# A two-layer decoder on one core: new orders for the attention and the state-space stage, and two places for the first group's scores

## The chip, the cores and the metric

The kernel runs on one core of one Trainium2 chip. The metric is device time in microseconds, the median of repeated runs. The program is written for five engines with semaphores between them: PE (matrix multiply, with PEld for its weight loads), DVE (vector), ACT (scalar), POOL (GpSimd) and SP, which here issues most of the DMAs.

## The reference, cut to what matters

Six sublayers, each with a LayerNorm ahead of it and a residual sum, on x of 32 sequences of 128 tokens and width 128:

```python
x = x + attn0(ln(x))        # 16 heads of width 8, grouped projections
x = x + xattn0(ctx, ln(x))  # 8 heads of width 16 on a masked context of width 256
x = x + moe(ln(x))          # gate, two experts of eight one after the other, LayerNorm
x = x + ssd(ln(x))          # in-projection, convolution of 4 taps, chunked state space, gate, out-projection
x = x + depool(ln(x), ctx)  # patch context gathered by running counts, plus a projection
x = x + ffn(ln(x))          # low-rank feed-forward with GELU
```

In `attn0` the scores are taken twice: once as q k^T for the row maxima, once transposed, from which the exponentials come.

## The kernel before

The 32 sequences are worked in eight groups of four (`NG` = 8, `G` = 4), so a tile is 128 partitions by 512 columns. There are three stages. The attention stage runs from the start to about 560 us, the expert stage to about 708 us, and the last stage (state space, depooling, feed-forward) from there to the end.

In the first and the last stage the work of a group is cut into lanes, and each lane into steps. A lane is a Python generator per engine that yields after each step, and a step is what an engine does for it between two yields (often nothing). `ordered` gives every step of group g the time g times the period plus the step's number in a table, sorts all of them, and `follow` calls the lanes in that order. So the tables `ORDER_A` and `ORDER_C` set in what order each engine issues its instructions, and nothing else: engines go through their own row strictly in order, and what they wait for is said by semaphores. Both tables are the same for all engines.

Steps are named here by lane, number and, behind a point, group. The lanes of the attention stage: Q is the norm, the q, k and v projections of the first attention and the splitting of q and k into bf16 terms that go out to memory and back; S holds the eight score units for the maxima (S0 to S7: 8 matmuls of L1803 on PE, then `maxima` L1247 on DVE), the splitting of the maxima (S8, L1255 to L1259 on DVE), their turning on PE (S9, L1743) and the copy NM on ACT (S10, L1010). P is the second scores (L1803 and L1834), the exponentials (ACT L1002), the products with the values (L1755, L1758), the division on DVE (P10, `attended`, L1269 and L1273) and the projection with the residual sum X1. K is the context (K1: PE L1866, DVE L1326 and L1333; K3: L1873). L and R are the same as S and P for the cross attention (scores L1903, turning of the maxima L9 at L1743, second scores R0 to R3 at L1926 and L1929). G is the gate of the experts: G3 the logits (PE L1962, DVE `top`), G4 the rank matmuls (PE L1969 to L1974, ACT `lex`), G5 their reading on DVE (L1422 to L1438, `run` at L1431 among them). `s_pair` (banks 0 and 1 of PSUM) holds the scores for the maxima, `p_pair` (banks 2 and 3) those for the exponentials, `one` and `two` (banks 6 and 7) everything small.

The lanes of the last stage: L is the norm of the expert output, its scaling `tg` (POOL L893), the sum X3 (DVE L1556), its norm, the turning (PE L1736), the small projections (PE L2038, L2049; DVE `dtr` L1566), the convolutions (PE L2043) and z (PE L2061), and the chain of `dt` on DVE and ACT (L12). M is the state space: M0 turns xs and makes Gm; then for each of four sequences R on POOL (L908), a segment matmul on PE (L2090), EX on ACT (L1148), M on DVE (L1612) and the y matmuls (L2100); then Y and Yz (DVE L1620, L1625), their squares (ACT L1156), and M7, the out matmuls (PE L2108, L2112). D is the depooling: D0 (DVE `lf` L1647, PE L2121; POOL `cr`), D1 (DVE `cu`, `bi`, `OH` at L1654 to L1662; PE L2124), D2 (PE L2129, DVE `bnd`), D3 (PE L2135, DVE `sel`). N is the projection of the depooled sum and the feed-forward (N6: PE L2162 and DVE `Pt`; N7: four matmuls L2170 with the GELUs ACT L1205; N8: PE L2175 and DVE `Qt`; N9: PE L2181 and DVE X6).

## Time and profile before

| | us |
|---|---|
| median of three runs | 1155.48 |
| lowest and highest run | 1153.07, 1155.78 |
| the profiled execution, time | 1158.17 |
| its span in the trace | 1156.4 |
| TensorE's mean granted clock in it | 0.821 |

The profiled execution took 1.8 us more than its span, and 2.7 us more than the median of the runs. Every row below is of that one execution.
### The profile page before, as it was taken

Reading aid. Unit: us, or ns where it says so; the run is one execution under the profiler, and the core shown is the slowest. Engines: PE = TensorE matmul, PEld = TensorE weight load, DVE = VectorE, ACT = ScalarE, POOL = GpSimd, SP = SyncE. Lnnn points to the kernel's source line nnn. Section 1 sums busy time; section 2 is a strip of 40 time slices with the busy share of each in tenths; the row PEclk is TensorE's granted clock in tenths of the full one; section 3 lists DMA queues with packets and bytes.
Section 4 is the critical chain, followed back from the end, with each engine's and each line's share of the span. In section 5 each row is a group of like instructions: output and inputs, shape, how many; then the busy total and the mean of one; then the engine's idle time right before and its main releaser. Section 6 shows DMA issues by size and latency. Waiting matters only on the chain.

```text
span 1156.4 us, 20795 instructions
## 1 busy us (share of the span) xinstructions
PE 867.4 (75%) x7280; PEld 565.4 (49%) x7280; DVE 620.0 (54%) x1935; ACT 461.0 (40%) x905; POOL 408.2 (35%) x534
## 2 busy tenths in 40 slices
PE   2365998989898989865187682787978888787875
PEld 1123565656564656554076571353644545364442
DVE  1325576777777666442778373347364653736441
ACT  2032334444344424211054352446555454654531
POOL 4783031505051313221268584223233231423310
PEclk8577989999999969866599796777878888787875
DMA  6512140413131300200443341000010110000000
GB/s 215 151 46 102 51 134 26 136 51 111 47 103 56 93 6 7 66 10 1 131 127 103 109 139 40 0 28 28 1 37 1 37 37 1 29 1 28 9 10 10
DMA packets 56087, 66.98 MB, mean 58 GB/s; under 512 B 8302, under 2 KB 48499, under 8 KB 54192
## 3 DMA queue, kind: packets, MB, share of 16 engines
q1 hardware_dynamic: 51392, 55.35, 16.1%
q0 software_dynamic: 4592, 10.30, 2.6%
q8 instruction: 60, 0.98, 0.4%
q14 instruction: 43, 0.35, 0.1%
HBM read 40.59 MB, written 26.55 MB: 58 GB/s over the span
## 4 chain that ended last, share of the span: by engine, by line
PE 57%; DVE 16%; issue 9%; POOL 7%; ACT 6%; DMA 4%; SPq 1%; POOLq 0%; ACTq 0%; DVEq 0%
PE banks L2043 5%; PE banks L1755 5%; PE banks L1758 4%; PE banks L1803 4%; PE banks L1834 3%; PE banks L2090 3%; DVE mx L1247 3%; PE banks L2108 3%; PE banks L2112 2%; POOL slots L882 2%; PE banks L1903 2%; PE banks L1736 2%; DVE AT L1269 2%; PE banks L1926 2%; POOL fused L882 2%
## 5 line engine op out<-in xcount | busy, mean ns | idle before, releaser
L731 POOL TENSOR_TENSOR norm_rstd<-norm_ve,halfneg 128x4 f32<-128x4 f32 x56 | 57.1, 1019 | 378.0 <-DVE norm_ve L1242 327.3
L1002 ACT ACTIVATE PT<-banks 128x1024 f32<-128x1024 f32 x96 | 98.2, 1023 | 206.1 <-PE banks L1834 133.0
L1247 DVE TENSOR_REDUCE mx<-banks 128x8 f32<-128x1024 f32 x96 | 117.4, 1223 | 107.5 <-PE banks L1803 69.9
L1269 DVE RECIPROCAL AT<-banks 128x256 f32<-128x256 f32 x32 | 53.8, 1724 | 44.2 <-PE banks L1758 44.2
L1736 PE MATMUL banks<-ident,norm_xn 128*128 128x128 f32 x160 | 33.4, 347 | 47.5 <-ACT norm_xn L961 47.5
L961 ACT ACTIVATE norm_xn<-X,norm_shift,norm_rstd 128x128 f32<-128x128 f32 x128 | 52.4, 481 | 39.6 <-POOL norm_shift L733 39.6
L1755 PE MATMUL banks<-PT,V 128*32 128x128 f32 x1536 | 59.7, 304 | 0.0
L2043 PE MATMUL banks<-YNT,wconv 128*128 128x512 f32 x128 | 58.2, 599 | 0.0
L750 POOL TENSOR_TENSOR xb<-Xin,WR 128x512 f32<-128x512 f32 x8 | 10.1, 1262 | 135.5 <-DVE X L1317 135.5
L1755 PEld LDWEIGHTS banks<-PT,V 128*32 128x32 f32 x1536 | 45.8, 122 | 24.4 <-issue 22.9
L2017 PE MATMUL banks<-W,HS 128*128 x320 | 46.2, 288 | 15.3 <-issue 13.5
L1087 ACT ACTIVATE HS<-banks,wt 128x128 f32<-128x128 f32 x160 | 45.6, 368 | 26.3 <-PE banks L2003 26.3
L1926 PE MATMUL banks<-QT,KT 32*128 32x128 f32 x512 | 45.3, 326 | 13.2 <-ACT PT L1002 12.5
L1758 PE MATMUL banks<-PT,block 128*32 128x512 f32 x384 | 54.9, 648 | 0.0
L1736 PEld LDWEIGHTS banks<-ident,norm_xn 128*128 128x128 f32 x160 | 24.4, 181 | 62.4 <-issue 53.4
L1803 PE MATMUL banks<-terms_even 48*128 48x128 bf16 x512 | 28.6, 239 | 33.8 <-DVE mx L1247 15.2
L1926 PEld LDWEIGHTS banks<-QT,KT 32*128 32x128 f32 x512 | 38.1, 223 | 25.3 <-ACT PT L1002 19.0
L2017 PEld LDWEIGHTS banks<-W,HS 128*128 128x128 f32 x320 | 39.1, 192 | 22.1 <-issue 21.6
L2090 PE MATMUL banks<-R,after 128*128 128x512 f32 x64 | 47.7, 838 | 0.8 <-ACT EX L1148 0.8
L908 POOL TENSOR_TENSOR R<-tri,dA 128x512 f32<-128x512 f32 x32 | 33.5, 1046 | 37.5 <-DVE dA L1589 25.2
L1803 PEld LDWEIGHTS banks<-terms_even 48*128 48x128 bf16 x512 | 16.2, 102 | 61.9 <-DVE mx L1247 21.2
L2003 PE MATMUL banks<-xgT,wt 128*128 128x128 f32 x320 | 45.8, 290 | 0.5 <-issue 0.4
(297 smaller groups left out, 2062.3 us busy)
## 6 DMA issues: line engine op xcount, KB each, us to landing
parts_out<-parts SPq DMA_DIRECT2D x16, 384.0 KB, 2.6
terms_even<-parts_out SPq DMA_DIRECT2D x16, 384.0 KB
terms_odd<-parts_out SPq DMA_DIRECT2D x16, 384.0 KB
xg<-slots SPq DMA_DIRECT2D x40, 129.0 KB
CT<-in_ctx_t SPq DMA_DIRECT2D x8, 512.0 KB, 5.1
parts_out<-parts SPq DMA_DIRECT2D x16, 256.0 KB, 2.2
C<-in_ctx SPq DMA_DIRECT2D x8, 512.0 KB, 4.0
xg<-slots SPq DMA_DIRECT2D x40, 66.0 KB
```

Source lines behind the costliest of these rows:

```text
L731: pg.tensor_tensor(N.rstd[:], N.ve[:], halfneg[:, 0:G], ALU.pow).then_inc(pool_link, 1)
L1002: ac.activation(PT[:, at // 2 % NPT, 2 * (k % 2):2 * (k % 2) + 2, :].rearrange("p j n -> p (j n)"), p_pair, ACT.Exp, scale=scale).then_inc ...
L1247: v.tensor_reduce(mx[:, :, heads].rearrange("p b h -> p h b"), s_pair.rearrange("p (h b c) -> p h b c", h=2, b=G), AX.X, ALU.max).then_inc ...
L1269: v.reciprocal(AT[:, half], heads_sum[:, half]).then_inc(vec_link, 1)
L1736: ins = nc.tensor.transpose(dst[:, cols(b)], src[:, b, 0:D], ident[:])
L1755: mm(heads_out[32 * j:32 * j + 32, cols(b)], V[:, b, j, at * i:at * i + 32], pt[:, j, cols(b)], start=i == 0 and b == 0, stop=last and b = ...
L1758: ins = mm(heads_sum[32 * j:32 * j + 32, :], ones[:, at - width * i:at - width * i + 32], pt[:, j, :], start=i == 0, stop=last, skip_group ...
L1803: ins = mm(dst[:, cols(b)], first[rows, c, cols(b)], second[rows, c, cols(b)], start=b == 0, stop=closed, skip_group_check=True)
L1926: mm(dst[:, cols(b)], KT[g % 2][strip, i, cols(b)], QT[strip, cols(b)], start=b == 0, stop=False, skip_group_check=True)
L2017: ins = mm(bank[4 + Q % 2][:, cols(k)], HS[:, Q % 2, k, c, :], w("w2")[:, bass.ds(at_expert[k] + 128 * c, 128)], start=c == 0, stop=c == E ...
L2043: ins = mm(dst, wconv[:, i, a:a + n], YNT[:, :, i:i + S], start=i == 0, stop=i == TAPS - 1)
L2090: mm(bank[2][:, :], after[:], R[:, t % 2].rearrange("u h t -> u (h t)"), start=True, stop=True).then_inc(seg_psum, 1)
```

## The change

There are three edits. The first gives both tables new numbers, and lets each engine have its own: `ORDER_A` and `ORDER_C` are now dictionaries by engine, made from one table and a dictionary of shifts for each engine. For the attention stage all the shifts are empty; for the last stage each engine has two to ten. The second edit lets the eight score units of group 0, and of group 0 alone, go to `s_pair` and `p_pair` in turn: PE then waits for the maxima of the unit before the last one, not of the last. The third is a wait on DVE ahead of the sum X3 of a group for the sum X4 of the group two before it, whose buffer it takes.

```diff
-def ordered(period, lanes, moved={}):
+def ordered(period, lanes, moved={}, shifts={}):
...
-            steps += [(at + t, rank, k, name, g) for k, t in enumerate(times)]
+            steps += [(at + t + shifts.get((name, k), 0.0), rank, k, name, g) for k, t in enumerate(times)]
...
-    "K": [-5.47, 17.51, 43.74, 47.15],
...
+    "K": [1.03, 14.35, 44.79, 45.92],
...
+ORDER_A = {e: ordered(T_A, TIMES_A, {("Q", 1): -16.5}, d) for e, d in SHIFTS_A.items()}
...
-    "L": [-11.05, -7.06, -3.07, -1.53, 4.04, 5.05, 6.31, 10.82, 15.53, 15.77, 17.59, 19.39, 19.88],
...
+    "DVE": {("L", 3): -4.26, ("L", 10): -4.16, ("L", 12): -3.86, ("M", 0): 1.04, ("M", 1): 0.45, ("M", 7): 2.01,
+           ("N", 6): 4.11, ("N", 7): 3.53},
...
+    "L": [-44.31, -29.33, -25.5, -10.35, -0.74, 5.53, 9.55, 10.39, 11.49, 12.82, 19.33, 19.27, 24.83],
...
+ORDER_C = {e: ordered(T_C, TIMES_C, {}, d) for e, d in SHIFTS_C.items()}
...
-            def maxima(n, heads, mx):
+            def maxima(n, heads, mx, pair):
 
                 dve.wait_ge(s_psum, 2 * n + 2)
                 v.tensor_reduce(mx[:, :, heads].rearrange("p b h -> p h b"),
-                                s_pair.rearrange("p (h b c) -> p h b c", h=2, b=G), AX.X, ALU.max).then_inc(max_ready, 1)
+                                pair.rearrange("p (h b c) -> p h b c", h=2, b=G), AX.X, ALU.max).then_inc(max_ready, 1)
...
-                    maxima(MAX_AT["S", g] + k, slice(head, head + 5, 4), mx0)
+                    maxima(MAX_AT["S", g] + k, slice(head, head + 5, 4), mx0, p_pair if g == 0 and k % 2 else s_pair)
...
                 dve.wait_ge(x2b_ready, NG)
+                if g >= 2:
+                    dve.wait_ge(x4_ready, g - 1)
                 v.tensor_tensor(X3[g % 2][:], tg[:], X2b[:, G * g:G * g + G, :], ALU.add).then_inc(x3_ready, 1)
...
-                    if MAX_AT["S", g] + k >= 1:
+
+                    if g == 0 and k >= 2:
+                        pe.wait_ge(max_ready, k - 1)
+                    if g >= 1:
                         pe.wait_ge(max_ready, MAX_AT["S", g] + k)
-                    scores0(s_pair, g, k, QP[g % 2], KP[g % 2], True)
+                    scores0(p_pair if g == 0 and k % 2 else s_pair, g, k, QP[g % 2], KP[g % 2], True)
...
-            follow(ORDER_C, {"L": l_lane, "M": m_lane, "D": d_lane, "N": n_lane})
+            follow(ORDER_C["PE"], {"L": l_lane, "M": m_lane, "D": d_lane, "N": n_lane})
```

On PE in the attention stage, from the unit P6 of a group on, before (L1834 after L1803 is a P unit, L1969 to L1974 are G4, L1743 is the turning L9, L1866 is K1):

```order
L1803 MATMUL banks<-terms_odd 128x128 x8
L1834 MATMUL banks<-NM,SEL 128x512 x2
L1969 MATMUL banks<-oh,tri_bf 128x64
L1971 MATMUL banks<-oh,ones_bf 128x48
L1971 MATMUL banks<-oh,ones_bf 128x32
L1971 MATMUL banks<-oh,ones_bf 128x16
L1974 MATMUL banks<-oh,ones_bf 128x16 x4
L1803 MATMUL banks<-terms_even 128x128 x8
L1743 MATMUL banks<-ident_bf,mp 100x128 x4
L1866 MATMUL banks<-CT,W 128x512 x2
L1803 MATMUL banks<-terms_odd 128x128 x8
L1834 MATMUL banks<-NM,SEL 128x512 x2
```

and in the changed kernel, where L1803 is L1825, L1834 is L1859, L1743 is L1765, L1866 is L1891 and G4 is L1994 to L1999 (the row directly ahead of these is K1, L1891 MATMUL banks<-CT,W, and behind P5 now stands G3, L1987):

```order
L1994 MATMUL banks<-oh,tri_bf 128x64
L1996 MATMUL banks<-oh,ones_bf 128x48
L1996 MATMUL banks<-oh,ones_bf 128x32
L1996 MATMUL banks<-oh,ones_bf 128x16
L1999 MATMUL banks<-oh,ones_bf 128x16 x4
L1825 MATMUL banks<-terms_even 128x128 x8
L1825 MATMUL banks<-terms_odd 128x128 x8
L1859 MATMUL banks<-NM,SEL 128x512 x2
L1777 MATMUL banks<-PT,V_1 32x128 x16
L1780 MATMUL banks<-PT,block 32x512 x4
L1825 MATMUL banks<-terms_even 128x128 x8
L1765 MATMUL banks<-ident_bf,mp 100x128 x4
```

K1 now stands ahead of the rank matmuls, and the turning of the cross attention's maxima behind P7 and a further score unit, where it stood directly behind them.

On PE in the last stage, from Gm (L2078) on, before:

```order
L2078 MATMUL banks<-Cm,Bm 128x128 x4
L2121 MATMUL banks<-lf,tri 128x4
L2090 MATMUL banks<-R,after 128x512
L1736 MATMUL banks<-ident,norm_xn 128x128 x4
L2090 MATMUL banks<-R,after 128x512
L2100 MATMUL banks<-M,xdt 64x128 x4
L2124 MATMUL banks<-cu,decay 128x512
L2090 MATMUL banks<-R,after 128x512
L2100 MATMUL banks<-M,xdt 64x128 x4
L2129 MATMUL banks<-ones_c,OH 128x1 x4
L2162 MATMUL banks<-YNT,W 128x512
L2090 MATMUL banks<-R,after 128x512
```

and in the changed kernel, where L2090 is L2115, L2100 is L2125, L2121 is L2146 and L2162 is L2187:

```order
L2103 MATMUL banks<-Cm,Bm 128x128 x4
L2115 MATMUL banks<-R,after 128x512
L1758 MATMUL banks<-ident,norm_xn 128x128 x4
L2115 MATMUL banks<-R,after 128x512
L2125 MATMUL banks<-M,xdt 64x128 x4
L2146 MATMUL banks<-lf,tri 128x4
L2115 MATMUL banks<-R,after 128x512
L2125 MATMUL banks<-M,xdt 64x128 x4
L2187 MATMUL banks<-YNT,W 128x512
L2115 MATMUL banks<-R,after 128x512
L2125 MATMUL banks<-M,xdt 64x128 x8
L2195 MATMUL banks<-Pt,V1w 128x512 x4
```

The matmul of `lf` no longer stands ahead of the first segment matmul, and those of `cu` and `OH` (L2124, L2129) have left the four segments: they now stand behind L2195 (L2170 before).

On DVE in the last stage, around the four M, before:

```order
L1612 TENSOR_TENSOR M<-EX,Gm 128x512
L1654 SCALAR_TENSOR_TENSOR cu<-C,cr,gb 128x128 x4
L1658 TENSOR_SCALAR bi<-banks 128x4
L1659 TENSOR_SCALAR bw<-bi 128x4
L1660 TENSOR_TENSOR bi<-bi,bw 128x4
L1662 TENSOR_SCALAR OH<-iota_row,bi 128x128 x4
L1612 TENSOR_TENSOR M<-EX,Gm 128x512
L1666 TENSOR_SCALAR bnd<-banks 128x512
L1710 COPY Pt<-banks 128x512
L1612 TENSOR_TENSOR M<-EX,Gm 128x512 x2
L1556 TENSOR_TENSOR X_0<-tg,X2b 128x512
```

and in the changed kernel (M is L1634, `cu` L1676, `OH` L1684):

```order
L1634 TENSOR_TENSOR M<-EX,Gm 128x512 x2
L1676 SCALAR_TENSOR_TENSOR cu<-C,cr,gb 128x128 x4
L1680 TENSOR_SCALAR bi<-banks 128x4
L1681 TENSOR_SCALAR bw<-bi 128x4
L1682 TENSOR_TENSOR bi<-bi,bw 128x4
L1684 TENSOR_SCALAR OH<-iota_row,bi 128x128 x4
L1634 TENSOR_TENSOR M<-EX,Gm 128x512 x2
L1732 COPY Pt<-banks 128x512
L1642 SCALAR_TENSOR_TENSOR terms_even<-xs,WP,banks 128x512 x2
L1647 TENSOR_TENSOR Yz<-terms_even,sz 128x512 x2
L1688 TENSOR_SCALAR bnd<-banks 128x512
```

The second M stands ahead of `cu`, `bnd` behind Yz, and X3 has left this place. X3 is now that of a group one further on, and stands behind X4, ahead of the statistics of the N lane, and so ahead of `dtr`. On PE, N9 (L2181, between the two convolutions before) stands ahead of the small projections, and N8 ahead of the out matmuls. On ACT the norm of the expert output stands behind the copy `dp`, where it stood between two EX; on POOL the second norm of the L lane stands between the second and the third R.

## Rows read from the trace of the kernel before

**Rows 1.** The page, part 2: PE's clock in 40 slices, in tenths.
```profile
PEclk8577989999999969866599796777878888787875
```

**Rows 2.** Windows: us, busy PE, PEld, DVE, ACT, POOL, clock, DMA.
```profile
110.00:440.00 330.00, 294.38 (x3680) 186.99 (x3680) 224.40 (x563) 127.42 (x196) 97.32 (x112) 0.92 0.24 74
...
708.00:1157.00 449.00, 343.24 (x1584) 208.13 (x1584) 209.35 (x760) 219.03 (x423) 121.40 (x144) 0.78 0.06 18
```

**Rows 3.** Timeline at the start: start, us, engine, line, operation, [idle before <-releaser].
```profile
43.85 1.23 DVE L1247 TENSOR_REDUCE mx<-banks 128x8 f32<-128x1024 f32 x1 [11.10 <-PE banks L1803]
...
45.14 0.61 PE L1803 MATMUL banks<-terms_even 48*128 48x128 bf16 x8 [1.35 <-DVE mx L1247]
45.81 1.23 DVE L1247 TENSOR_REDUCE mx<-banks 128x8 f32<-128x1024 f32 x1 [0.73 <-PE banks L1803]
...
53.37 0.20 POOL L698 COPY run<-first_row 128x16 f32<-128x16 f32 x1
...
58.90 0.20 DVE L1255 CAST mp<-mx 128x64 bf16<-128x64 f32 x1
```

**Rows 4.** PE's waits, 160 to 440 us: us in total, times, longest.
```profile
PE banks L1803 <- DVE mx L1247: 8.7, 11, 1.4
PE banks L1743 <- DVE run L1431: 8.4, 5, 1.7
```

**Rows 5.** The chain of waits, K1 of group 1: start, us, what.
```profile
131.97 1.77 PE banks L1866 x4
```

**Rows 6.** PE's timeline, one group of the attention stage.
```profile
273.07 0.40 PE L1803 MATMUL banks<-terms_even 48*128 48x128 bf16 x8 [1.16 <-ACT NM L1010]
...
296.67 3.38 PE L1866 MATMUL banks<-CT,W 128*128 128x512 f32 x4
...
328.28 0.40 PE L1803 MATMUL banks<-terms_odd 48*128 48x128 bf16 x8 [1.16 <-ACT NM L1010]
```

**Rows 7.** PE's waits, 760 to 1115 us: us in total, times, longest.
```profile
PE banks L2121 <- DVE lf L1647: 36.8, 7, 5.3
```

**Rows 8.** PE's timeline, one group of the last stage.
```profile
1019.37 1.25 PE L2175 MATMUL banks<-terms_even,W 128*32 128x512 f32 x8
...
1023.42 3.70 PE L2043 MATMUL banks<-YNT,wconv 128*128 128x512 f32 x8
1026.96 1.05 PE L2181 MATMUL banks<-V2w,Qt 128*128 128x128 f32 x8
...
1043.12 2.05 PE L2090 MATMUL banks<-R,after 128*128 128x512 f32 x2
...
1048.96 1.12 PE L2124 MATMUL banks<-cu,decay 128*128 128x512 f32 x2 [0.75 <-DVE cu L1654]
...
1056.62 1.13 PE L2170 MATMUL banks<-Pt,V1w 32*128 32x512 f32 x4
...
1061.51 0.58 PE L2108 MATMUL banks<-ones_f,terms_even 128*128 128x1 f32 x2 [1.30 <-ACT terms_even L1156]
```

**Rows 9.** DVE's timeline, the same group.
```profile
1045.84 1.22 DVE L1612 TENSOR_TENSOR M<-EX,Gm 128x512 f32<-128x512 f32 x1 [1.68 <-ACT EX L1148]
1046.99 1.91 DVE L1654 SCALAR_TENSOR_TENSOR cu<-C,cr,gb 128x128 f32<-128x128 f32 x4
...
1051.22 0.68 DVE L1612 TENSOR_TENSOR M<-EX,Gm 128x512 f32<-128x512 f32 x1
```

**Rows 10.** POOL's timeline, the same group.
```profile
1040.70 1.04 POOL L908 TENSOR_TENSOR R<-tri,dA 128x512 f32<-128x512 f32 x1 [0.32 <-DVE dA L1589]
...
1045.48 1.04 POOL L908 TENSOR_TENSOR R<-tri,dA 128x512 f32<-128x512 f32 x1
...
1049.86 1.35 POOL L893 TENSOR_TENSOR tg<-norm_xn,WR 128x512 f32<-128x512 f32 x1 [1.10 <-ACT norm_xn L961]
```

**Rows 11.** Windows of 2 us, PE alone: us, busy, clock, DMA.
```profile
1040.00:1042.00 2.00, 0.00 (x0) 0.57 0.00 0
...
1062.00:1064.00 2.00, 2.00 (x11) 0.50 0.00 0
```

54 lines of the change are left out of this document (35 added, 19 removed), and 13 rows, old and new, of tables (ORDER_A, TIMES_A).

## The prediction, made before the changed kernel had run

> **What bounds the kernel now.** I read the page's slices first, then the long windows, then PE's waits in the two stages that repeat eight times, then the timelines of one group. The slices show a clock that falls below its upper level in most of them [rows 1]. In the windows PE has 294.4 of 330 us in the attention stage and 343.2 of 449 us in the last one, where the next engine, ACT, has 219.0; the granted clock is 0.92 in the one and 0.78 in the other [rows 2]. So PE carries both stages, and what can be won without taking work away is what PE waits and what it runs at the lower clock. The order decides both, since every engine goes through its row in turn.
>
> In the attention stage the largest waits of PE between 160 and 440 us, which is five groups, are two: 8.7 us for maxima, and 8.4 us in which the turning of the cross attention's maxima stands still until the gate's ranks have been read from the bank that both use [rows 4]. In the last stage one wait is far ahead: 36.8 us in seven groups for `lf`, 5.3 us in each [rows 7]. Most of it is not `lf` itself but the chain of `dt` that is ahead of it on DVE. At the very start, one score unit and one maximum take turns [rows 3].
>
> **The start: two places for the scores.** The maxima of group 0 come every 1.96 us (43.85, 45.81, and so on for eight), of which DVE works 1.23 and waits 0.73 for the next scores; PE waits 1.35 for DVE in the same cycle [rows 3]. With two places PE fills one while DVE reads the other (0.61 against 1.23), so DVE's own pace is left. Eight maxima then take 8 x 1.23 = 9.84 us and end near 53.7 in place of 58.80. The next step, the splitting, also waits for the constants that POOL makes, whose last one ends at 53.57 [rows 3]. That cover is as good as gone, but not short: both are there at 53.7. So the splitting starts at 53.7 and not at 58.90: **5.2 us**. Less than 4.5 is not to be had by these rows unless the later steps of group 0 were held by something else; what else is late there is POOL's row of norms and constants for the next groups, which could hold back all of it. I bound this term by 0 and 5.5 and take 5.2, since the row shows DVE and PE alone in turn.
>
> **The attention loop.** The turning now stands behind P7 and a score unit, and K1 ahead of the rank matmuls. The wait of 8.4 / 5 = 1.7 us per group is then covered by P7 and one unit on PE. What is late next is the second maximum of the following group, which on DVE now stands behind the rank step; the score unit that needs it waits about as long as such units did before (part of the 8.7 us), so I leave that sum as it is. K1 took 3.38 us in the group shown, right behind the wait [rows 6], and 1.77 in another [rows 5]: the two levels of the clock. What it takes ahead of the wait no row shows, between the full 1.6 us less and nothing; I take a quarter, 0.4, since a clock that is up when K1 starts now may still fall later in the period. That is 2.1 us per group. R0 goes ahead of the k and q projections, q1 ahead of the second scores: the same matmuls in another place, 0. The period was 328.28 - 273.07 = 55.2 us [rows 6]. Five groups run in full loop (the last ones have no successor): 5 x 2.1 = **10.5 us**. Bounds: 0, where the new waits take all back, and 5 x 5 = 25, where the lower clock that follows the waits also goes.
>
> **The last stage, one period.** Between the moment the first convolution starts and the same moment of the next group, 50.6 us on average, step by step:
> - N9 leaves the place between the two convolutions, 1.05 us [rows 8]: 1.0 earlier from there on.
> - The matmul of `lf` no longer leads. R is there at 1040.70 + 1.04 = 1041.74, the first segment matmul started at 1043.12 [rows 8, 10]: 1.35 earlier.
> - The four segments: 1056.62 - 1043.12 = 13.5 us before [rows 8]. Their second M no longer stands behind `cu` to `OH` (1046.99 to 1051.22, 4.2 us [rows 9]), but the third does. I add up DVE's row: 2.7 until the first M (1045.84 - 1043.12); the second M, a segment and an EX later, ends at 6.1 by my estimate; then 4.2, and two M and Pt for 2.1: 12.4, and 0.5 for the next point. That is 0.6 earlier.
> - The next point: M took 1.22 us where an R ran on POOL beside it (1045.48 to 1046.52) and 0.68 where none did [rows 9, 10]. POOL's row now has a norm between the second and the third R, so the second M meets the third R: + 0.5, as counted.
> - Behind the segments: `cu`'s matmul (1.12 [rows 8], 1.0 from start to start), `OH`'s (0.1) and N8 (1.25 [rows 8]) now stand ahead of the out matmuls, of which the wait of 1.30 [rows 8] covers as much: 1.0 later.
> - Behind the out matmuls: N8's 1.25 are gone, N9 is there with 0.9 at the upper clock or 1.8 at the lower one: 0.1 later.
>
> Sum: 1.0 + 1.35 + 0.6 - 1.0 - 0.1 = 1.85; the chain that leads into Y ends earlier than PE's row by a little more, and I take **2.0 us per group, 7 x 2.0 = 14 us**. The head of the stage pays about 0.4 (the norm of group 1 stands ahead of a copy of group 0), the tail about 0.8 (`sel` ahead of X4), and group 0 has its `lf` gain besides: 0 together. Bounds: 0 and 7 x 5.5 = 38.
>
> Two rules bear on this. The clock first: PE does nothing from 1040 to 1042, the clock falls there (0.57 in the mean), and it is at 0.50 again under the out matmuls, after the thin stretch of the segments [rows 11]. The Trainium skill (TensorE: Matmul & The Clock Gate, "What's actually happening") has it that the throttled state is the default and that activity lifts it; the trace agrees, with its 0.57 and 0.50 behind two such stretches. By it a shorter hole may keep 2.4 GHz, which is the rival on the faster side below. The second rule speaks against the change. The Trainium skill (SBUF — State Buffer, "Who interferes with whom") says that a DVE operation with two SBUF inputs and a GpSimd operation that reads SBUF hold a shared port in turn, whole instructions at a time. The row of M agrees (1.22 against 0.68), and by it a closer row of R costs the 0.5 counted above, 3.5 us in all; without it the last stage would give 17.5.
>
> **The wait that is added** stands on DVE ahead of X3. X4 of the same buffer is directly ahead of it in DVE's row, so it costs one completion, 0.1 at most. But X3 now has `dtr` behind it, and the convolutions wait for that.
>
> **Sum.** 5.2 + 10.5 + 14 = 29.7 us. The expert stage (148 us) is only shifted. 1158.17 - 29.7 = 1128.5 for the profiled execution, which is 2.7 over the median: **1126 us**.
>
> **Rivals.**
> (a) The clock goes with the waits, faster. Where PE's hole ahead of the segments shrinks from 5.3 to about 4 us, the clock may not fall, or not twice per group. In price: the two segment matmuls and the turning at the lower clock (2.05 for the first of them [rows 8], half of that at the upper level) about 2 us, the out matmuls up to 3.5 us per group. Half of it in both stages: 7 x 2.7 + 5 x 1.5 = 26 us more, 1100 us. For it: the hole shrinks. Against: 4 us is still a hole, and the segments stay thin.
> (b) The loops keep their length. Both are chains over four engines, and a wait that goes on PE can come back a few steps on at another queue: the rank step now delays the second maximum, R is later by a norm on POOL. Then only the start is left, with some 5 us of the loops: 1145 us. For it: 8.7 us of waits for maxima show how tight DVE is there.
> (c) Nothing: POOL's constants or norms hold back group 0, and (b) besides: 1155 us, within 3.5.
> (d) Slower: X3 late. X3 needs `tg` from POOL (1.35 us [rows 10]), and that the norm on ACT, which now stands behind the squares and `dp`. In my sum `tg` ends some 2 us ahead of X4, since X4 waits for the last of the out matmuls and `tg` for their first half only; each us beyond that slack delays `dtr` and with it both convolutions. At 4.7 us late it costs 2.7 x 7 = 19 us, and with loops that win nothing, 1155.5 - 5 + 19 = 1169. It decides from (5 + 3.5) / 7 = 1.2 us beyond the slack. Against it: ACT is busy only 219 of 449 us.
>
> **How the numbers follow.** Forecast 1126 (1110 to 1139): 0.5. (a) 0.15, (b) 0.2, (c) 0.08, (d) 0.07. About 0.3%, 3.5 us, is what a measurement of this kernel can tell from no change. Faster by more: 0.5 + 0.15 + 0.2 = 0.85. Same: 0.08. Slower: 0.07. The range leaves out half of (a) and (c) and (d), 0.2 in all: 1102 to 1148.
>
> **What would show it.** At the start: eight maxima with a pace of 1.2 to 1.25 us and a splitting at 53 to 54. In the attention loop: no wait of the turning for `run`, K1 at 1.8 to 2 us, a period of 52 to 53.5. In the last stage: the first segment matmul without a wait for `lf`, with `dt` or R as its releaser and a hole of 4 to 4.5 us; the first two M with nothing between them; a period of 48 to 49 us. The forecast is wrong if the clock's mean in the last stage rises over 0.85 (then (a)), if a period is as before (then (b)), or if DVE waits for `tg` ahead of X3 (then (d)).

## The result, and the profile after

The changed kernel takes **1089.04 us** (median of four runs, 1087.37 to 1097.90), the kernel before 1155.63 beside it: a ratio of 0.944, with a 95% interval of 0.9385 to 0.9495. The forecast was 1126 (1102 to 1148). The direction was right and the size was not: 66.6 us were won, and 29.7 were forecast. The profiled execution took 1087.37 us with a span of 1085.6 and a mean granted clock of 0.853 (0.821 before). Medians and ratios are those of fast runs: one run each of e5, e6 and e18 below fell in a slower state and is left out.

Where the 70.8 us of span went, by stage (both profiled executions):

| | before | after | change | forecast |
|---|---|---|---|---|
| start to the first NM copy of group 0 | 60.89 | 56.18 | -4.7 | -5.2 |
| seven periods of NM to NM, attention | 378.88 | 350.74 | -28.1 | -10.5 |
| rest of the attention stage | 122.1 | 115.5 | -6.6 | 0 |
| expert stage and the head of the last stage | 167.5 | 166.9 | -0.6 | 0 |
| seven periods of the first convolution, last stage | 345.01 | 319.02 | -26.0 | -14 |
| tail | 82.1 | 77.3 | -4.8 | 0 |

The page gives the shortest summary: PE is busy for less time with the same 7280 matmuls (867.4 us before).

```profile
PE 834.3 (77%) x7280; PEld 537.5 (50%) x7280; DVE 611.9 (56%) x1935; ACT 462.5 (43%) x905; POOL 407.8 (38%) x534
...
PEclk9566999999899999956599797778978789898885
```

33 us of busy PE are gone though no matmul is. That is the clock [rows 1]: the time for which PE was busy at 0.50 fell from 264.6 to 196.3 us, and half of that difference is 34 us. It is about half of the 70.8 us of span.

**The start** came as forecast. DVE's and POOL's timeline of the changed kernel (start, us, engine, line, operation, [idle before <-releaser]):

```profile
39.50 9.14 DVE L1267 TENSOR_REDUCE mx<-banks 128x8 f32<-128x1024 f32 x8 [6.69 <-PE banks L1825]
...
53.43 0.20 POOL L718 COPY run<-first_row 128x16 f32<-128x16 f32 x1
53.66 0.20 DVE L1275 CAST mp<-mx 128x64 bf16<-128x64 f32 x1 [5.02 <-POOL run L718]
```

Eight maxima take 9.14 us, 1.14 each (1.23 with the wait of 0.73 before [rows 3]), and end at 48.6. The splitting starts at 53.66, 5.24 us earlier than before; it now waits 5.02 us for POOL's constants. They are what bounds the start, and a third place for the scores would win nothing there.

**The attention stage.** PE's waits in the changed kernel from 160 to 420 us (us in total, times, longest), which answer to [rows 4]:

```profile
PE banks L1825 <- DVE mx L1267: 10.8, 14, 1.4
PE banks L1912 <- ACT XT L1057: 3.6, 5, 0.7
PE banks L1765 <- DVE run L1451: 2.2, 5, 0.4
```

The wait for `run` fell from 1.7 to 0.4 us per group, the one for maxima grew a little. All of PE's waits in five periods (162.95 to 439.77 us, and 154.25 to 406.92), added up on its timeline, fell from 30.4 to 19.7 us, 2.1 per group. But the period fell by more, and the windows show with what. Five periods and then the last one, NM copy to NM copy, of the kernel before (us; busy PE, PEld, DVE, ACT, POOL; clock; DMA):

```profile
109.94:381.71 271.77, 242.55 (x3074) 153.92 (x3074) 186.04 (x472) 109.66 (x170) 81.23 (x95) 0.94 0.26 82
381.71:439.77 58.06, 51.83 (x606) 33.08 (x606) 38.13 (x91) 17.59 (x27) 16.15 (x18) 0.82 0.13 37
...
420.00:425.00 5.00, 5.00 (x38) 3.45 (x34) 3.03 (x5) 1.02 (x1) 0.00 (x0) 0.50 0.00 0
```

and of the changed kernel:

```profile
104.52:359.52 255.00, 235.60 (x3074) 149.73 (x3074) 184.01 (x472) 110.65 (x171) 78.57 (x92) 0.97 0.30 86
359.52:406.92 47.40, 43.18 (x606) 27.83 (x606) 34.63 (x91) 17.94 (x27) 13.18 (x17) 1.00 0.18 51
```

The last period alone lost 10.7 us, 8.7 of them busy PE on the same 606 matmuls: its clock went from 0.82 to 1.00. The five ahead of it lost 3.4 us each, 1.4 of it busy PE. Over all seven periods (4020 records of matmuls in both kernels) PE was busy for 310.7 us instead of 325.5, 14.9 less, and waited for 40.1 us instead of 53.3, 13.3 less. The rest of the attention stage lost 4.0 us of busy PE and the tail 3.8, out of 6.6 and 4.8.

**The last stage**, in parts: starts on PE's timeline, means over groups 1 to 6. "V1" is the first of N7's four matmuls and "out" the first of the out matmuls M7; the decay matmul is D1's, and u2 is N8's.

| | before | after | change | forecast |
|---|---|---|---|---|
| first convolution to first segment | 19.55 | 17.41 | -2.15 | -2.35 |
| first segment to V1 | 12.99 | 11.42 | -1.57 | -0.6 |
| V1 to out | 5.06 | 7.22 | +2.17 | +1.0 |
| out to the next convolution | 12.54 | 10.09 | -2.45 | +0.1 |
| period | 50.15 | 46.14 | -4.0 | -1.85 |

PE's timeline of one group of the changed kernel, beside [rows 8]:

```profile
981.93 2.08 PE L2115 MATMUL banks<-R,after 128*128 128x512 f32 x2 [4.37 <-POOL R L928]
...
994.68 1.90 PE L2195 MATMUL banks<-Pt,V1w 32*128 32x512 f32 x4 [0.77 <-ACT terms_even L1225]
996.51 2.08 PE L2149 MATMUL banks<-cu,decay 128*128 128x512 f32 x2
...
998.60 1.47 PE L2200 MATMUL banks<-terms_even,W 128*32 128x512 f32 x8
1000.00 1.95 PE L2133 MATMUL banks<-ones_f,terms_even 128*128 128x1 f32 x16
1001.80 2.03 PE L2137 MATMUL banks<-woutn,Yz 128*128 128x128 f32 x16
```

Before, the clock was at 0.50 under the out matmuls (L2108 and L2112, 3.66 + 3.76 us in nearly every group [rows 11]). Now it falls a few us ahead of them, on the decay matmul, which takes 2.08 instead of 1.12, and is back when they start: 1.95 + 2.03. That holds in five of the groups 1 to 7; in groups 2 and 3 they still take 3.57 + 3.76, and these two periods are 49.5 and 48.4 us instead of 45. The hole ahead of the segments shrank from 5.25 to 4.37 us, and the clock falls in it as before: the first segment matmul takes 2.08 us in all eight groups (2.05 before [rows 8]).

The segments won more than forecast on DVE. DVE's costliest lines over seven groups (busy us, mean ns of one, idle before), of the kernel before and then of the changed one:

```profile
L1612 DVE TENSOR_TENSOR M<-EX,Gm 128x512 f32<-128x512 f32 x28 | 22.9, 816 | 14.6 <-ACT EX L1148 14.6
...
L1662 DVE TENSOR_SCALAR OH<-iota_row,bi 128x128 bf16<-128x128 f32 x28 | 9.2, 392 | 0.2
L1659 DVE TENSOR_SCALAR bw<-bi 128x4 f32<-128x4 f32 x7 | 4.1, 583 | 0.2
```

```profile
L1634 DVE TENSOR_TENSOR M<-EX,Gm 128x512 f32<-128x512 f32 x28 | 21.0, 752 | 19.6 <-ACT EX L1168 19.6
...
L1684 DVE TENSOR_SCALAR OH<-iota_row,bi 128x128 bf16<-128x128 f32 x28 | 6.1, 282 | 0.2
L1681 DVE TENSOR_SCALAR bw<-bi 128x4 f32<-128x4 f32 x7 | 1.2, 170 | 0.2
```

`OH`, `bw` and M became 3.1, 2.9 and 1.9 us cheaper in seven groups, 1.1 us per group. Over all eight groups, before, `tg` on POOL lay beside 12 of the 32 `OH` and an R beside five of the eight `bw`; now nothing on POOL lies beside either. M still meets POOL, 16 of 32 times (12 before), but takes 0.81 us beside it instead of 1.04. `cu` became 1.6 dearer (10.2 to 11.8). That is most of the 1.0 by which this part beat its forecast.

### The profile page after: what moved, and what is told of

Same layout as the page of the kernel before. It is cut to its first block, busy times and chain, and to the rows that moved or that the text cites. A ratio compares the mean times of both kernels' runs of the same rounds, so it can differ in the third digit from the quotient of the medians.

```text
span 1085.6 us, 20795 instructions
## 1 busy us (share of the span) xinstructions
PE 834.3 (77%) x7280; PEld 537.5 (50%) x7280; DVE 611.9 (56%) x1935; ACT 462.5 (43%) x905; POOL 407.8 (38%) x534
## 4 chain that ended last, share of the span: by engine, by line
PE 52%; DVE 15%; issue 13%; POOL 12%; ACT 5%; DMA 2%; SPq 1%; POOLq 0%; DVEq 0%; ACTq 0%
PE banks L2068 5%; PE banks L2115 4%; PE banks L1777 3%; PE banks L1951 3%; PE banks L1780 3%; PE banks L1859 3%; PE banks L1928 3%; PE banks L1825 3%; POOL fused L902 2%; POOL slots L902 2%; PE banks L2195 2%; DVE mx L1267 2%; PE banks L1758 2%; PE banks L2137 2%; PE banks L2133 2%
## 5 line engine op out<-in xcount | busy, mean ns | idle before, releaser
L2115 PE MATMUL banks<-R,after 128*128 128x512 f32 x64 | 51.0, 891 | 35.8 <-POOL R L928 34.9
L1777 PE MATMUL banks<-PT,V 128*32 128x128 f32 x1536 | 54.7, 286 | 0.0
L1780 PE MATMUL banks<-PT,block 128*32 128x512 f32 x384 | 51.4, 608 | 0.0
L938 POOL TENSOR_TENSOR yr<-yse,halfneg 128x4 f32<-128x4 f32 x8 | 8.1, 1007 | 113.4 <-DVE yse L1652 113.4
L1777 PEld LDWEIGHTS banks<-PT,V 128*32 128x32 f32 x1536 | 41.1, 114 | 16.5 <-issue 14.0
L1951 PE MATMUL banks<-QT,KT 32*128 32x128 f32 x512 | 41.4, 305 | 8.2 <-ACT PT L1022 6.9
L2018 PE MATMUL banks<-ident,xg 128*128 128x128 f32 x80 | 17.0, 298 | 36.8 <-DMA xg<-slots 25.4
L1951 PEld LDWEIGHTS banks<-QT,KT 32*128 32x128 f32 x512 | 34.7, 205 | 20.6 <-ACT PT L1022 12.6
L1723 DVE TENSOR_TENSOR X<-banks,X4b 128x512 f32<-128x512 f32 x8 | 5.5, 692 | 69.8 <-PE banks L2179 69.8
```

Source lines behind the costliest of these rows:

```text
L1777: mm(heads_out[32 * j:32 * j + 32, cols(b)], V[:, b, j, at * i:at * i + 32], pt[:, j, cols(b)], start=i == 0 and b == 0, stop=last and b = ...
L1780: ins = mm(heads_sum[32 * j:32 * j + 32, :], ones[:, at - width * i:at - width * i + 32], pt[:, j, :], start=i == 0, stop=last, skip_group ...
L1951: mm(dst[:, cols(b)], KT[g % 2][strip, i, cols(b)], QT[strip, cols(b)], start=b == 0, stop=False, skip_group_check=True)
L2115: mm(bank[2][:, :], after[:], R[:, t % 2].rearrange("u h t -> u (h t)"), start=True, stop=True).then_inc(seg_psum, 1)
```

## The experiments

Two theories. **C, the clock:** the edits took away about the waiting that was counted, and the rest is matmuls that now run at the upper clock. **The rivals:** the waits were worth more than counted, one part leads the others, or the clock only follows. Where steps are moved, `placed(order, steps, to)` puts steps (lane, number, offset of the group) right ahead of the step `to` in each group, or behind it with `True`. "Ratio" is always to the kernel before.

### The three edits apart, and a filled hole

**e1** (old tables, two places), **e2** (new attention table alone), **e3** (new last-stage table and the wait ahead of X3 alone).

> The kernel before with one edit alone: the score units of group 0 go to two places in turn. The whole change gave 66.6 us. Theory C (the clock): the edits take away about the waiting that was counted, and the rest of the gain is matmuls that now run at the upper clock. This edit has little clock in it: eight maxima at a pace near 1.14 us, the splitting at 53.7 instead of 58.9, 1150.4 us (1149 to 1152). Theory B (the two places are worth more, since every later step of group 0 leads through the attention stage): 1140 us or less.

> The kernel before with the new order of the attention stage alone; the last stage and the place of group 0's scores are as before. The attention stage of the changed kernel ended 39.5 us earlier, 5.2 of it by the start. Theory C: the new order alone makes the groups 50.3 us apart instead of 55.4, K1 takes 1.77 us in all groups, the granted clock from 110 to 440 us is 0.97 or more: 1155.5 - 34 = 1121.5 us (1118 to 1126). Theory B (the start leads the rest): 1130 us or more.

> The kernel before with the new order of the last stage and the wait ahead of X3 alone. The last stage of the changed kernel was 30.9 us shorter. If the stages are independent: 1155.5 - 31 = 1124.5 us (1121 to 1128), seven periods of 46.2 us, cu and OH at 1.13 and 0.87 us, the out matmuls at 1.88 us in most groups. If the last stage gains because the clock comes out of a denser attention stage in a better state, it gains about the 14 us forecast: 1141 us.

Measured: 1153.04 us, ratio 0.9965 (0.9932 to 0.9997); 1125.54, 0.9724 (0.9677 to 0.9771); 1125.13, 0.9730 (0.9678 to 0.9782). The three losses of 0.35, 2.76 and 2.70% sum to 5.8%, and the whole change has 5.6%. So the parts are independent as far as these intervals can tell, and both tables won twice or more what was forecast. In e3 the periods, the clock under the out matmuls (upper in six of the groups 1 to 7) and the 4.37 us hole are those of the changed kernel.

**e4** fills the hole ahead of the `lf` matmul in the kernel before:

```diff
                 ins.then_inc(xg_turned, 1)
+                pe.wait_ge(silu_ready, 5 * g + 4)
+                for _ in range(4):
+                    mm(bank[1][:, :], ident[:], W[:, 0:512], start=True, stop=True)
                 yield
```

> The kernel before, with four matmuls of 128x512 per group in PE's hole of 5.25 us ahead of the lf matmul. They write bank 1, which is free then and is written anew later, so the output stays the same. They are 3.8 us of extra work per group at the upper clock, 7.6 at the lower one. Theory C for the last stage (the lower clock behind the hole was worth some 2 us for the first two segment matmuls and 3.5 for the out matmuls per group): the first segment matmul falls from 2.05 to 1.02 us, the out matmuls from 3.6 to 1.9, and the kernel gets faster by up to 7 x 3.5 = 25 us, 1131 us; if only the segments keep the clock and not the out matmuls, 1155.5 - 7 x 1.5 = 1145 us. Rival W (order and waits made the gain, the clock is its by-product): the periods stay at 50 us or grow by what the added matmuls push, 1155 to 1165 us.

Measured: 1149.59 us, 0.9912 (0.9880 to 0.9944). Faster, with 32 matmuls of 128x512 more to do, which no count of work or of waits can give. The segment matmuls went to 1.10 us in every group; the out matmuls stayed at the lower clock. So the two falls of the clock in a period are separate, and the fall in the hole ahead of the segments is not what slows the out matmuls.

### The hole in the changed kernel, and the steps one by one

**e5** puts the same four matmuls into the changed kernel.

> The changed kernel with the same four matmuls of 128x512 per group in the hole of 4.4 us ahead of the first segment matmul. Theory C: the two segment matmuls and the turning between them go from 2.08, 1.60 and 1.06 us to about 1.10, 1.10 and 0.60, as they did in the kernel before with the same fill (there 8.1 us were won in all), 1089 - 8 = 1081 us (1079 to 1085). Rival: the hole is too short now, the added matmuls end after R is there and push the segments, 1089 to 1095 us.

Measured: 1100.19 us, 0.9488 (0.9406 to 0.9570). The 8 us that the same fill won before did not come. The interval overlaps that of the changed kernel, so a loss is not shown by the times alone; but in the profiled executions the seven periods of the last stage take 332.2 us instead of 319.0, for a reason that neither theory had. The segment matmuls did go to 1.12 us. But the second M and `cu` now come 1.9 and 2.0 us sooner, counted from the first R, and DVE meets POOL's second pair of R at another point. The timeline of one group:

```profile
900.77 2.04 POOL L928 TENSOR_TENSOR R<-tri,dA 128x512 f32<-128x512 f32 x2
900.83 1.01 DVE L1681 TENSOR_SCALAR bw<-bi 128x4 f32<-128x4 f32 x1
...
901.87 0.96 DVE L1682 TENSOR_TENSOR bi<-bi,bw 128x4 f32<-128x4 f32 x1
```

Two operations on 4 columns, 0.17 us each elsewhere, take 1.0 each: the length of an R. Over seven groups `bw` and the second `bi` have 5.4 and 5.1 us (1.2 and 1.1 in the changed kernel). In such groups R is late too, PE waits 2.5 us for it at the third segment, and the way from the first segment to V1 is 13.8 us in three groups and 15.1 in a fourth, where it was 11.5. The out matmuls are at the lower clock in three groups, where it was two.

**e6** moves N8 ahead of the out matmuls on PE; **e7** moves D1 and D2; **e8** moves K1 and L9 in the attention stage. All three start from the kernel before.

```diff
+ORDER_C_PE = placed(ORDER_C, [("N", 8, -1)], ("M", 7, 0))
```
```diff
+ORDER_C_DVE = placed(placed(ORDER_C, [("D", 1, 0)], ("M", 4, 0), True), [("D", 2, 0)], ("M", 7, 0), True)
+ORDER_C_PE = placed(ORDER_C, [("D", 1, 0), ("D", 2, 0)], ("N", 7, -1), True)
```
```diff
+ORDER_A_PE = placed(placed(ORDER_A, [("K", 1, 0)], ("G", 4, -2)), [("L", 9, -1)], ("S", 1, 1), True)
```

> The kernel before with one step moved on PE: N8 (u2, 1.25 us) of a group stands ahead of the out matmuls of the next and not behind them. It fills the wait of 1.30 us there. Theory C: with less of a hole right ahead of them the out matmuls (3.6 + 3.6 us, lower clock) run at the upper clock in most groups, and PE's row loses N8 behind them: 7 x (1.2 + 1.9) = 22 us, about 1135 us. Rival W: the out matmuls stay at the lower clock, since they were low already from the V1 matmuls on; N8 is only hidden, 7 x 1.2 = 8 us less at most, 1148 us or more.

> The kernel before with the depooling's steps D1 and D2 moved alone: on DVE cu to OH behind the second M and bnd behind Yz, on PE their matmuls (1.1 us) ahead of the out matmuls. Prediction's size: the segments become 0.6 us per group shorter, 4 us in all, 1151 us. What the changed kernel's trace suggests: cu takes 1.13 us and not 1.91, OH 0.87 and not 1.88, since no R stands beside them on POOL, and the four segments take 11 us and not 13.5: 7 x 2.5 = 17 us, 1138 us; if the out matmuls also rise to the upper clock, 1130 us or less. Rival: cu and OH stay at 1.9, since R1 and R2 of this kernel's POOL row still lie beside them, and nothing is won.

> The kernel before with two steps moved on PE in the attention stage and nothing else: K1 ahead of the rank matmuls, and the turning L9 behind the second score unit that follows them. Prediction's size: 2.1 us in each of five groups, 10.5 us, 1145 us. Theory C: the wait of 1.7 us goes, and K1 and its neighbours run at the upper clock too: 3.5 to 5 us per group, 1130 to 1138 us. Rival: this pair is worth nothing alone, since the score unit of the next maximum waits instead (rival b of the prediction): 1152 us or more.

Measured: e6 1162.78 us, 1.0043 (1.0005 to 1.0080); e7 1154.26, 0.9971 (0.9939 to 1.0003); e8 1141.02, 0.9862 (0.9806 to 0.9918). N8 alone does not help: the out matmuls are at the upper clock in two of seven groups only, V1's third and fourth at the lower one (2.65 us) in five, and the kernel is slightly slower. D1 and D2 alone win nothing that can be told from none. K1 and L9 win about 16 us, where 10.5 were forecast for all of the attention loop. In e7 PE waits for the late third M as well, 11.9 us in six groups.

**e9** moves q1 (L3), an edit costed at nothing; **e10** is e6 and e7 together; **e11** puts two matmuls right ahead of the out matmuls in the kernel before; **e12** is the changed kernel with N8 back behind them.

```diff
+ORDER_A_PE = placed(ORDER_A, [("L", 3, -1)], ("P", 0, 0))
```
```diff
+                for _ in range(2):
+                    mm(bank[2][:, :], ident[:], W[:, 0:512], start=True, stop=True)
                 for b in range(G):
                     for k in range(2):
                         if b == 0:
                             pe.wait_ge(ysq_ready, 2 * g + k + 1)
```
```diff
+ORDER_C["PE"] = placed(ORDER_C["PE"], [("N", 8, -1)], ("M", 7, 0), True)
```

> The kernel before with one step moved on PE in the attention stage: q1 (L3, one matmul of 128x512) stands ahead of the second scores P0 and not behind them. The prediction costed this edit at nothing. Moving K1 and L9 alone brought the period from 54.8 to 52.4 us, the changed kernel has 50.9; of PE's waits the one for NM (5.8 us in five groups, ahead of P0) is still there with K1 and L9 moved and gone in the changed kernel. Theory C: q1 covers that wait, 1.0 to 1.2 us per group, and a hole less keeps the clock up: 7 x 1.1 = 8 us or more, 1142 to 1149 us. Rival (costed rightly): nothing, 1153 us or more, since q1 then waits for the turned XT itself.

> The kernel before with D1 and D2 late on DVE and PE and N8 ahead of the out matmuls on PE, together. Alone the first gave 3.5 us and the second cost 5.8, with the out matmuls at the lower clock in most groups. Theory D (dense work right ahead of the out matmuls is where the clock's fall now lands; it takes both steps, 2.3 us at the upper clock, to get past it): out at 1.95 + 2.03 us in most groups, a way from out to the next convolution of 9 to 10 us instead of 12.5, periods of 47 to 48 us: 1155.5 - 7 x 2.5 = 1138 us or less. Rival: the two add up, 1158 us, and what brings the upper clock back under the out matmuls is the earlier start of the segments.

> The kernel before with two matmuls of 128x512 per group put into the 1.3 us wait right ahead of the out matmuls. They write bank 2, which the segments no longer need, and the output stays the same. Theory D: the lower clock falls on them, as on the decay matmul and u2 in the changed kernel; the out matmuls start 0.6 us later (2.5 if both run low) and take 4.0 instead of 7.4 us: 1 to 3 us won per group, 1135 to 1149 us. Rival: the fall comes when the out matmuls come, whatever stands ahead of them (they are thin, one column each at first), and the kernel is 0.6 to 2.5 us per group slower, 1160 to 1173 us.

> The changed kernel with N8 behind the out matmuls again, on PE alone. Theory D: the decay matmul alone (1.1 us) is not enough ahead of them, the out matmuls run at the lower clock in most groups (3.6 + 3.7 us instead of 1.95 + 2.03): 7 x 2 to 3 us slower, 1103 to 1110 us. Rival: the clock there was won by the earlier segments, the out matmuls stay fast and start up to 1.2 us earlier: 1082 to 1090 us.

Measured: e9 1160.86 us, 1.0001 (0.9962 to 1.0040); e10 1164.70, 1.0061 (1.0033 to 1.0088); e11 1139.59, 0.9843 (0.9811 to 0.9874); e12 1107.72, 0.9568 (0.9520 to 0.9617).

e9: the cost of nothing was right for this step alone; the wait for NM became one for XT (6.0 us in five groups).

e11 is the plainest of all. PE's timeline:

```profile
995.65 1.70 PE L2172 MATMUL banks<-Pt,V1w 32*128 32x512 f32 x4 [0.77 <-ACT terms_even L1205]
997.27 3.61 PE L2105 MATMUL banks<-W,ident 128*128 128x512 f32 x4
1000.68 1.95 PE L2110 MATMUL banks<-ones_f,terms_even 128*128 128x1 f32 x16
1002.49 2.03 PE L2114 MATMUL banks<-woutn,Yz 128*128 128x128 f32 x16
```

Work of no use (L2105; each matmul of 128x512 leaves two records, so x4 are two) takes the lower clock on itself, 3.61 us, and the out matmuls follow at 1.95 + 2.03 in each of the groups 1 to 7. They start 2.0 us later and end 1.4 earlier, and the matmuls behind them have the upper clock too: V1 to out is 1.9 us longer, out to the next convolution 3.9 shorter (8.65), the period 47.8 us instead of 50.15. The rest, 0.5, is in the segments, where PE's waits for `cu` went (2.3 us in six groups before) and those for M fell from 8.2 to 4.5. 18 us are won with 16 matmuls added and no step moved.

e12 shows the same from the other side. Without N8 ahead of them:

```profile
1013.48 1.18 PE L2170 MATMUL banks<-cu,decay 128*128 128x512 f32 x2
...
1014.85 3.66 PE L2154 MATMUL banks<-ones_f,terms_even 128*128 128x1 f32 x16
1018.37 3.40 PE L2158 MATMUL banks<-woutn,Yz 128*128 128x128 f32 x16
```

The out matmuls are at the lower clock in all the groups 1 to 7, and 18.7 us are lost, 2.7 per group, with one step of 1.1 us moved. Not all of it is the clock: PE's wait for `dtr` grew from 4.4 to 8.1 us in six groups, 0.6 per group.

e10 had its clock as theory D of its expectation said (out at about 1.95 + 2.03 in seven of seven groups) and still lost: PE now waits 2.0 us for the late third M (11.9 us in six groups), `sel` and `dp` come late, and in four groups the fall covers all of V1, the decay matmul and u2, 8.9 to 9.4 us from V1 to out. In groups 2 and 4 no fall shows there at all, and V1 to out takes 5.66 us. So these two moves are worth nothing by themselves; the late third M, which the earlier segments of the changed kernel would cover, is my reading of why, and was not tried by itself.

### What starts the fall, and what the waits alone were worth

**e13** moves L9 alone in the kernel before; **e14** puts a matmul of 128x384 between the second and the third V1 matmul of the changed kernel; **e15** takes `cu` to `OH` ahead of the second M again on DVE; **e16** adds one matmul of 128x512 right ahead of out.

```diff
+ORDER_A_PE = placed(ORDER_A, [("L", 9, -1)], ("S", 1, 1), True)
```
```diff
+ORDER_C["DVE"] = placed(ORDER_C["DVE"], [("D", 1, 0)], ("M", 4, 0))
```
```diff
                     elif k >= 2:
+                        if k == 2:
+                            mm(bank[2][:, 0:384], ident[:], W[:, 0:384], start=True, stop=True)
                         pe.wait_ge(hf_ready, 4 * g + k - 1)
```

> The kernel before with the turning L9 alone moved on PE, behind the second score unit; K1 stays behind the rank matmuls and the first score unit. With K1 moved as well the kernel was 16.7 us faster, of which the wait for run is 1.7 us in each group and the rest the clock (the last group's period went from 58.1 to 47.6 us, its granted clock from 0.83 to 1.00). If taking away the wait is what keeps the clock up, this half does the same: 1136 to 1146 us, no wait for run, K1 at 1.9 us in all groups. If it is K1's place ahead of the rank matmuls: the wait goes but the last period stays near 56 us, 1146 to 1152 us.

> The changed kernel with one matmul of 128x384 per group (0.7 us at the upper clock) in the gap of 0.77 us between the second and the third V1 matmul, where PE waits for a GELU. Theory D: the fall of the clock ahead of the out matmuls follows the thin stretch of the last segments and V1; with that gap filled it comes later or not at all: decay matmul at 1.1 us, V1 to out in 5.7 to 6.5 us instead of 7.2, 1076 to 1085 us. Rival: the fall starts from the waits further ahead, the fill only pushes V1 by 0 to 0.7 us per group, 1089 to 1096 us, or, if it moves the fall onto the out matmuls, 1100 us.

> The changed kernel with cu to OH ahead of the second M on DVE again, on DVE alone (its matmuls stay late on PE). The prediction sized this move at 0.6 us per group: 1093 us. What the traces show: DVE's small operations wait for whole R instructions of POOL (bw 0.17 us, but 1.01 us with an R beside it), so it depends on where the R pair lies: here R2 and R3 run right behind the first M, cu to OH take 3.5 to 5 us instead of 2.4 to 3.3 and hold the second M up: 7 x 1.5 to 3 us, 1100 to 1110 us. Rival: it is free, since the third M is held up now and the second was before: 1087 to 1091 us.

> The changed kernel with one matmul of 128x512 per group right ahead of the out matmuls, in bank 2, which is free then. In five of its seven periods the out matmuls run at the upper clock (period 45.1 us), in two at the lower one (48.4 us). Theory D: with more dense work ahead the two become like the others and save 3.3 us each, while every group pays 0.95 us (2.0 where the matmul falls into the lower clock): 1089 - 7 + 7 to 14, 1089 to 1096 us. Rival (the two groups come from further ahead): 1096 to 1103 us.

Measured: e13 1142.66 us, 0.9878 (0.9855 to 0.9902); e14 **1076.65**, 0.9302 (0.9285 to 0.9320); e15 1111.20, 0.9589 (0.9549 to 0.9630); e16 1090.32, 0.9428 (0.9379 to 0.9476).

e13: the wait for `run` is gone from the periods, K1 takes 1.98 us in seven of the eight groups, and the seven periods fell by 16.4 us. The kernel before has seven such waits, but only five of them, 1.69 us each, lie in these periods, 8.5 us in all; the two behind them stay (2.0 and 1.4 us). PE waited for 8.8 us less in the seven periods and was busy for 7.7 less on the same matmuls (317.9 for 325.5). The last period went from 58.1 to 50.5 us, 5.8 of it busy PE. K1's own move (e8) adds nothing that these intervals can show. Windows of e13, the five periods and the last:

```profile
111.55:372.77 261.22, 240.84 (x3074) 153.51 (x3074) 185.25 (x472) 110.23 (x170) 79.95 (x93) 0.95 0.26 85
372.77:423.29 50.52, 46.00 (x606) 29.63 (x606) 36.54 (x91) 17.70 (x26) 15.66 (x19) 0.93 0.12 43
```

e14: with a matmul of no use in the gap, the decay matmul takes 1.12 us in all groups, V1 to out falls from 7.2 to 5.66, and in the groups 1 to 7 all the first out matmuls are at 1.95. In two of these groups the fall comes later, under the second half of the out matmuls (3.55 and 3.66); in the other five none shows behind the segments. 12.4 us are won over the changed kernel, and the two intervals don't touch.

e15 came out 1 us above its range, and the reason in its expectation was wrong. `cu` and `OH` took 1.14 and 0.87 us in the group below; an R lay beside three of the 32 `cu` and no `OH`. What holds DVE up is PE's row, in which the `lf` matmul D0 now stands behind the first y matmul. DVE's timeline:

```profile
907.99 1.14 DVE L1697 SCALAR_TENSOR_TENSOR cu<-C,cr,gb 128x128 f32<-128x128 f32 x4
910.59 0.16 DVE L1701 TENSOR_SCALAR bi<-banks 128x4 f32<-128x4 f32 x1 [1.46 <-PE banks L2167]
```

PE then waits for M (13.7 us in six groups, 4.4 in the changed kernel), and the out matmuls are at the lower clock in five of six groups. So D1's place on DVE has to fit D0's place on PE: this is read from the row, and D0 was not moved by itself.

e16: the out matmuls run at the upper clock in all the groups 1 to 7, and each pays for the added one: 8.2 to 9.8 us from V1 to out in six of them, where it was 7.2. What the two slow groups win, the others pay.

**e17** puts real work in the gap: D1's matmul of the next group, taken from ahead of u2. **e18** fills the gap in the kernel before, as e14 does.

```diff
+            def decayed(g):
+                pe.wait_ge(patch_step, 5 * g + 2)
+                mm(bank[1][:, :], decay[:], cu[:].rearrange("q b c -> q (b c)"), start=True, stop=True
+                   ).then_inc(patch_psum, 1)
...
                     elif k >= 2:
+                        if k == 2 and g + 1 < NG:
+                            decayed(g + 1)
                         pe.wait_ge(hf_ready, 4 * g + k - 1)
```

> The changed kernel with real work in the gap that the last run but two filled with a matmul of no use: the decay matmul D1 (1.1 us) stands between the second and the third V1 matmul, where it was ahead of u2. All outputs are computed. Theory D (the fall ahead of the out matmuls follows the thin V1 stretch, and the gap there sets it off): the upper clock holds as it did with the matmul of no use (1076.7 us there), V1 to out goes from 5.7 to 4.9 or 5.2 us, 1071 to 1077 us. Rival: the stretch needs the decay matmul where it was, right ahead of out, and without it the fall lands on the out matmuls as it did when N8 was moved back (1107.7 us): 1095 to 1108 us.

> The kernel before with one matmul of 128x384 per group in the gap of 0.77 us between its second and third V1 matmul. In this kernel PE then still waits 1.3 us for the squares ahead of the out matmuls. Theory D in its strong form (the V1 gap alone sets the fall off): the out matmuls run at the upper clock, 7 x 3.4 = 24 us, 1132 us. In its weaker form (each hole counts, and dense work right ahead of out is what matters): they stay at the lower clock, as the wait ahead of them is still there, 1155 to 1159 us.

Measured: e17 **1071.13 us**, 0.9246 (0.9190 to 0.9302), the lowest median of all and 18 us below the changed kernel, with nothing added to the work; e18 1146.22, 0.9883 (0.9847 to 0.9919). PE's timeline of e17:

```profile
978.39 1.13 PE L2201 MATMUL banks<-Pt,V1w 32*128 32x512 f32 x4
979.45 1.12 PE L2145 MATMUL banks<-cu,decay 128*128 128x512 f32 x2
980.50 1.48 PE L2201 MATMUL banks<-Pt,V1w 32*128 32x512 f32 x4
...
982.10 1.92 PE L2206 MATMUL banks<-terms_even,W 128*32 128x512 f32 x8
983.95 1.95 PE L2133 MATMUL banks<-ones_f,terms_even 128*128 128x1 f32 x16
```

Windows of 2 us, PE alone (us, busy, clock, DMA), over the third and fourth V1 matmul and over u2:

```profile
980.00:982.00 2.00, 2.00 (x9) 1.00 0.00 0
982.00:984.00 2.00, 2.00 (x13) 1.00 0.00 0
```

The fall that met the decay matmul and u2 does not come any more: behind the segments the granted clock stays at 1.00 in all the groups 1 to 7. The 1.92 us of u2 are its eight records of 0.62 us or less each, spread out and not slowed (1.03 us for the first ones in the changed kernel). Out is at 1.95 + 2.03, and the periods of the groups 1 to 6 are 42.7 to 43.9 us. e18 came out between its two forms: in groups 1 to 4 the first half of out takes 2.24 to 2.37 us and the second 3.5 to 3.7, in the last two both are at the lower clock. So in the changed kernel the gap between the V1 matmuls is what the second fall hangs on. In the kernel before, filling it only makes the fall later; the wait of 1.3 us ahead of out is still there, and that it does the rest is likely and not shown.

## Why the prediction was right or wrong

- **The start, 5.2 us:** right. 5.24 at the splitting, 4.7 at the first NM copy; e1 alone has 0.35%, 4 us, with an interval that begins at nearly nothing (0.03%). POOL's constants were as close a cover as said.
- **The attention loop, 10.5 us: failed at the clock.** The wait for `run` was counted rightly: five of the seven periods have it, 1.69 us each, and 0.45 of each is left. But the seven periods fell by 28.1 us. 13.3 of this are waits, where 8.5 were counted: taking away the wait of L9 alone accounts for 8.8 (e13), and the rest belongs to the other moves. 14.9 are busy PE on the same matmuls, 8.7 of them in the last period, where I took "a quarter, 0.4" per group for K1, 2 us in all. The clock's term stood on K1 alone; e13 has 7.7 us of it with L9 moved and nothing else. That the other moves cost or give nothing was wrong for their sum: e2 is 15 us faster than e8. It was right for q1 alone (e9). Which of the rest does it was not tried.
- **Behind the loops: terms put at nothing.** The rest of the attention stage won 6.6 us and the tail 4.8, 11.4 together, 7.8 of it busy PE. I had 0 for both.
- **The last stage, to the first segment:** right, -2.15 for -2.35. The period of 50.6 us that the prediction starts from is not in the trace (50.15 over the groups 1 to 6); nothing in the sum comes from it.
- **The segments:** mis-sized, -1.57 for -0.6. The 0.6 is 13.5 us, read in one of the longer groups, less an estimate of 12.9; from the mean of six groups, 12.99, it would have been 0.1, and 11.42 came. I counted 0.5 against the change for the closer row of R, where M became 0.3 us per group cheaper and `cu` 0.2 dearer, and nothing for what left DVE's side: `OH` and `bw` lost 0.86 us per group. In e5 the second `bi`, which reads two tiles, took 0.96 us beside an R and 0.16 without one. The Trainium skill (SBUF — State Buffer, "Who interferes with whom") says that a DVE instruction with two SBUF inputs and a GpSimd one that reads SBUF exclude each other on the shared port; the 0.96 us agree. I applied it to M only.
- **Behind the segments: failed.** "1.0 later" was 2.17, and "0.1 later" was 2.45 earlier. Both come from one step, the clock's place: I took the fall at 0.50 under the out matmuls as given. e11 and e12 show that its place can be moved by what stands ahead of them: 1.1 us of work moved ahead is worth 2.7 us per group, some 0.6 of it another wait. e14 and e17 show more, that with the gap between the V1 matmuls filled the fall stays away altogether, in five and in seven of the groups 1 to 7.
- **The wait ahead of X3:** no cost of it shows in DVE's row. The convolutions wait for `dtr`, 4.6 us over the seven periods, 0.65 each, which is the small side of rival (d). It was not tried by itself.
- **Rival (a)** gave 1100 us and was the nearest, and its reason was half right. The clock did come with the order, but not since the hole ahead of the segments shrank: that fall is there in every group, and filling its hole won 8 us in the kernel before and nothing that can be told in the changed one. It came at the out matmuls and in the attention stage. My own test for it, a mean clock of more than 0.85 in the last stage, was too coarse: over the whole stage it rose from 0.78 to 0.81 only, while PE was busy for 13.9 us less there (343.2 to 329.3).

In e4 the segment matmuls behind the filled hole took 1.10 us instead of 2.05. The clock rule of the Trainium skill (TensorE: Matmul & The Clock Gate, "What's actually happening"), that activity lifts the throttle, agrees with that. I used it for that hole only. The rows showed two stretches at 0.50 in each group [rows 11], and what stands ahead of the second one was the question to ask.

Left open: what share of the 66.6 us belongs to each single move in the attention table, what a D0 moved by itself does, and why groups 2 and 3 of the changed kernel keep the lower clock under out when the others don't.

## What to carry to other kernels

Where a clock falls at a known place in a period, ask what it lands on and which gap stands ahead of it, and put independent work that has slack there, ahead of the long group of matmuls that the chain waits for. A matmul of no use in the suspected gap is a quick test that moves no other step: here it gave 1.6% in the kernel before (e11) and, by the ratios, 1.5% in the changed one (e14), and real work in the same gap gave 2.1% (e17). Read the last period of a loop as well as the middle ones, and judge a step moved on DVE by what POOL does beside it at that moment.

## What the runs showed of the hardware

- Falls of the granted clock at the same place of the program had different lengths: on the two added matmuls of e11 it was over after 3.61 us, on the out matmuls of the kernel before it lasted through all of them, 3.66 + 3.76 us.
- From 420 to 425 us in the kernel before, PE was busy for 5.00 of 5.00 us and the granted clock was 0.50 throughout.
- With D1's matmul in a gap of 0.77 us, the second fall of each period, which showed in all the groups 1 to 7 of the changed kernel, showed in none (e17: 1.00 from 976 to 990 us).
- Added matmuls made both kernels faster: 32 of 128x512 by 0.9% (e4) and 16 by 1.6% (e11) in the kernel before, eight of 128x384 by 1.5% in the changed one (e14).
- Two operations of 4 columns on DVE took 1.01 and 0.96 us beside an R on POOL, and 0.17 and 0.16 without (e5).
